# Layer 3's recurrence, router and experts: three stages one after the other, or one stage by tiles of eight steps

## What was changed

`gru`, `router` and `experts` go; one block, `back`, holds the gathers, the recurrence, the router and the experts.

- The gathers stay sixteen, but each tile of four is turned and added to `x` on its own, between steps. The loads of layer 3's weights, their scaling and the fp32r split of the up weights stand in `sorted_glu`, on the DMA queue and GpSimd.
- The recurrence's sigmoids are tanh of half the argument (0.5 is scaled into the weights); both gates are one tanh of 128 columns, and `h` holds twice the state. Input and video products go straight into the PSUM bank of a pair of steps, six matmuls of 128 columns for two steps.
- Twelve steps run alone (`ALONE`), the other twenty between the work units of the experts, two steps in three units (`event`).
- The router works by tile, between steps; gates go through DRAM by tile.
- The experts go tile by tile, 12 units each: two shared gate and up pairs, and eight experts. Up products keep three fp32r passes. Down products are one plain fp32 matmul; the cast and the subtraction that split the hidden activation go. The shared SiLU is a tanh, GELU stays.
- Every loop is written out.

```diff
-def gru(nc, x, h, d, S):
-def router(m, tag, tokens, d, S, gates_dram, mode, EG, logits, gT, rows, s_w, loads):
-def experts(nc, tag, tokens, resid, result, d, S, gates_dram, *, route, E, chunks, kind, act_fn, wcols,
...
+KINDS = ("g0", "u0", "g1", "u1") + tuple(range(8))
+PER_TILE = len(KINDS)
+SLOTS = NT * PER_TILE
+ALONE = 12
+def event(s, half):
+    p = 2 * s + half
+    if not 0 <= s or p % 3 == 2:
+        return None, None
+    i = p - p // 3
+    t = ALONE + i // 2
+    return (t, i % 2) if t < T else (None, None)
+def back(nc, x, h, d, S, out, W, pos, from_slot, s_stored, stored, gates_dram):
...
+            pool.wait_ge(s_stored, stored)
+            for g in range(G):
+                nc.gpsimd.indirect_dma_start(rows[:, g, :], None, from_slot, bass.IndirectOffsetOnAxis(pos[:, g:g + 1], 0)
+                                             ).then_inc(s_rows[g // 4], 16)
...
+            def gru_gates(t):                                           # TensorE
+                pe.wait_ge(s_h, t + 1)
+                recurrent(t, 1, state(t))
+                recurrent(t, 0, state(t)).then_inc(s_pre, 1)
+                pair = t // 2 + 1
+                if 2 * pair < T:
+                    if t % 2 == 0:
+                        input_video(pair)
+                    else:
+                        input_x(pair)
+                if t % STEPS == 0 and t > 0:
+                    logits(t // STEPS - 1)
+                if t % STEPS == 2 and t > STEPS:
+                    turn_gates(t // STEPS - 1)
+            def gru_candidate(t):
+                pe.wait_ge(s_rh, t + 1)
+                recurrent(t, 2, rh[:]).then_inc(s_pre, 1)
...
+            def up_step(w):
+                if i == 0:
+                    pe.wait_ge(s_tok, k + 1)
+                if w >= 3:
+                    pe.wait_ge(s_mul, w - 2)
+                nc.tensor.matmul(up[:, w % 3, :], left[0], right[0], start=True, stop=False)
+                nc.tensor.matmul(up[:, w % 3, :], left[0], right[1], start=False, stop=False)
+                nc.tensor.matmul(up[:, w % 3, :], left[1], right[0], start=False, stop=True).then_inc(s_up, 1)
+            def down_step(w):
+                if i in (0, 2):
+                    return
+                pe.wait_ge(s_mul, w + 1)
+                nc.tensor.matmul(y[:, k % 2, :], EW[:, col:col + P], hb[:, w % 3, :], start=i == 1, stop=i == PER_TILE - 1
+                                 ).then_inc(s_down, 1)
...
+            for t in range(ALONE):
+                gru_gates(t)
+                if t in (2, 4, 6):
+                    turn_rows(t // 2)
+                gru_candidate(t)
+            for w in range(2):
+                up_step(w)
+            for s in range(SLOTS):
+                if s == 30:
+                    logits(NT - 1)
+                if s == 32:
+                    turn_gates(NT - 1)
+                gru(event(s, 0))
+                if s + 2 < SLOTS:
+                    up_step(s + 2)
+                gru(event(s, 1))
+                down_step(s)
...
+            def gru_gates(t):                                           # ScalarE
+                act.wait_ge(s_pre, 2 * t + 1)
+                nc.scalar.activation(zr[:], ..., ACT.Tanh).then_inc(s_zr, 1)
...
+            for s in range(-1, SLOTS - 1):
+                gru(event(s, 0))
+                act_step(s + 1)
+                gru(event(s, 1))
...
+            def gru_gates(t):                                           # VectorE
+                dve.wait_ge(s_zr, t + 1)
+                stt(rh[:], zr[:, 1, :], 1.0, state(t), ALU.add, ALU.mult).then_inc(s_rh, 1)
+                stt(q[:], zr[:, 0, :], -1.0, state(t), ALU.add, ALU.mult).then_inc(s_own, 1)
+                if t % STEPS == 0 and t > 0:
+                    route_first(t // STEPS - 1)
+                if t % STEPS == 1 and t > STEPS:
+                    route_weights(t // STEPS - 1)
+            def gru_candidate(t):
+                dve.wait_ge(s_hh, t + 1)
+                stt(p_[:], zr[:, 0, :], 1.0, hh[:], ALU.add, ALU.mult).then_inc(s_own, 1)
+                dve.wait_ge(s_own, 2 * t + 2)
+                stt(h[:, t, :], q[:], -0.5, p_[:], ALU.mult, ALU.add).then_inc(s_h, 1)
+                ...
+            for s in range(-1, SLOTS):
+                if s == 30:
+                    route_first(NT - 1)
+                    route_second(NT - 1)
+                if s == 31:
+                    route_weights(NT - 1)
+                    route_gates(NT - 1)
+                if s == 32:
+                    tokens(NT - 1)
+                gru(event(s, 0))
+                if s + 1 < SLOTS:
+                    mul(s + 1)
+                gru(event(s, 1))
+                if s >= PER_TILE and s % PER_TILE == 0:
+                    take(s // PER_TILE - 1)
+            take(NT - 1)
```

More of the change, by code:

```diff
@@ L1329, in sorted_glu @@
         s_load = [m.sem(f"load{i}") for i in range(len(LOADS))]
-        s_turn, s_take, s_up, s_act, s_mul, s_flip, s_hid, s_down, s_yev, s_stored = (
-            m.sem(k) for k in ("turn", "take", "up", "act", "mul", "flip", "hid", "down", "yev", "stored"))
-        s_back = [m.sem(f"back{k}") for k in range(NT)]
+        s_turn, s_take, s_up, s_act, s_mul, s_flip, s_hid, s_down, s_yev = (
+            m.sem(k) for k in ("turn", "take", "up", "act", "mul", "flip", "hid", "down", "yev"))
+        s_gru, s_e3, s_ready = m.sem("gru"), m.sem("e3"), m.sem("ready")
         block = m.block()
@@ L1341, in _ @@
         def _(sp):
+            for dst, key in fetch[0]:
+                sp.dma_start(dst, d[key]).then_inc(s_gru, 16)
+            sp.dma_start(W["ew"][:, 0:6 * P], d["e3_sw"]).then_inc(s_e3, 16)
+            sp.dma_start(W["ew"][:, 6 * P:].rearrange("p (e c) -> p e c", e=8), d["e3_wp"].rearrange("e p c -> p e c")).then_inc(s_e3, 16)
             sp.wait_ge(s_put, 16 * G)
@@ L1356, in _ @@
                                              ).then_inc(s_put, 16)
[L1357 to L1360, removed]
+            link = S["pool_chain"].on(pool)
+            pool.wait_ge(s_gru, 16 * len(fetch[0]))
+            frac = W["frac"]
+            link(nc.gpsimd.memset(frac[:, 0:1], 0.5))
+            link(nc.gpsimd.memset(frac[:, 1:2], 0.25))
+            flat = lambda a: a[:].rearrange("p g o -> p (g o)")
+            for a_, n, f in ((flat(W["gw"]), 2 * P, 0), (flat(W["gu"]), 3 * P, 1), (flat(W["gc"]), 2 * P, 0), (W["gb"], 2, 0)):
+                link(nc.gpsimd.tensor_tensor(a_[:, 0:n], a_[:, 0:n], frac[:, f:f + 1].to_broadcast([P, n]), ALU.mult))
+            pool.wait_ge(s_e3, 32)
+            experts = W["ew"][:, 6 * P:].rearrange("p (e c) -> p e c", c=2 * P)
+            for n in range(6):
+                at = slice(n * PART, (n + 1) * PART)
+                src, high, low = W["ew"][:, at], W["whi"][:, at], W["wlo"][:, at]
+                if n >= 2:
+                    src = experts[:, 2 * (n - 2):2 * (n - 1), 0:P]
+                    high, low = (a_.rearrange("p (e c) -> p e c", e=2) for a_ in (high, low))
+                link(nc.gpsimd.tensor_copy(high, src))
+                link(nc.gpsimd.tensor_tensor(low, src, high.bitcast(F32), ALU.subtract))
+            nc.gpsimd.memset(frac[:, 0:1], 0.5).then_inc(s_ready, 1)
+            pool.wait_ge(s_ready, 1)
         @block.tensor
@@ L1428, in _ @@
                     flip_hidden(j)
[L1429 to L1433, removed]
         @block.scalar
@@ L1479, in _ @@
                     nc.vector.tensor_copy(yT[:, j - 2, :], y[:, (j - 2) % 2, 0:P]).then_inc(s_yev, 1)
[L1480 to L1483, removed]
-def gru(nc, x, h, d, S):
[L1490 to L1501, removed]
-        block = m.block()
+KINDS = ("g0", "u0", "g1", "u1") + tuple(range(8))
@@ new lines @@
+PER_TILE = len(KINDS)
[9 more added lines that the diff above has]
+def back(nc, x, h, d, S, out, W, pos, from_slot, s_stored, stored, gates_dram):
+    GW, U, CV, B, EW, WHI, WLO, RW, RB = (W[k] for k in ("gw", "gu", "gc", "gb", "ew", "whi", "wlo", "rw", "rb"))
+    with Memory(nc, "back") as m:
+        rows = m.sb("rows", [P, G, P])
+        vid, h0 = m.sb("vid", [P, 3, 2, N]), m.sb("h0", [P, N])
+        zr = m.sb("zr", [P, 2, N])
+        rh, hh, q, p_ = (m.sb(k, [P, N]) for k in ("rh", "hh", "q", "p"))
+        v = {k: m.sb(k, [P, 4, 8]) for k in ("value", "score", "eq", "one", "two", "masked", "gates")}
+        red = {k: m.sb(k, [P, 4]) for k in ("mx", "sum", "inv")}
+        turned = m.sb("turned", [32, 2, P])
+        gate = m.sb("gate", [P, 2, 8, TILE])
+        thi, tlo = m.sb("thi", [P, 2, TILE], F32R), m.sb("tlo", [P, 2, TILE], F32R)
+        a, hb = m.sb("a", [P, 3, TILE]), m.sb("hb", [P, 3, TILE])
+        warm = m.sb("warm", [P, 1])
+        up, y, rec, misc = m.ps("up", [P, 3, BANK]), m.ps("y", [P, 2, BANK]), m.ps("rec", [P, 2, BANK]), m.ps("misc", [P, BANK])
+        s_rows = [m.sem(f"rows{k}") for k in range(NT)]
+        s_v, s_vid, s_rowT, s_x, s_pre, s_zr, s_hh, s_rh, s_own, s_h = (
```

(252 more changed lines are left out.)

410 lines of the change are left out of this document (27 added, 383 removed).

## What the kernel has to compute

```python
def step(h, xs):                                   # _L3_cond_ref, h starts at 0
    xzt, xrt, xht = xs                             # x @ W_z, x @ W_r, x @ W of this step
    z = jax.nn.sigmoid(xzt + h @ U_z + vz)         # vz = video @ C_z + b_z, and so on
    r = jax.nn.sigmoid(xrt + h @ U_r + vr)
    hh = jnp.tanh(xht + r * h @ U + vh)
    h_new = (1.0 - z) * h + z * hh
    return (h_new, h_new)
...
shared_out = jax.nn.silu(xf @ sw1) * (xf @ sw3) @ sw2          # _L3_ffn_ref, xf: the GRU's states
s = jax.nn.sigmoid((xf @ router_w.T).astype(jnp.float32))
_, topk_idx = jax.lax.top_k(s + router_bias, TOP_K)
s_sel = jnp.take_along_axis(s, topk_idx, axis=1)
denom = s_sel.sum(axis=1, keepdims=True)
gates = jnp.where(denom > 1e-09, s_sel / (denom + 1e-09), 1.0 / TOP_K)
h = jax.nn.gelu(jnp.einsum('nd,edh->neh', xf, ew1), approximate=False)
y = jnp.einsum('neh,ehd->ned', h, ew2)
...                                                # x + shared_out + sum of gate * y
```

## The kernel as it stood

| | us |
|---|---|
| median of three runs | 895.67 |
| profiled execution: its own time | 896.01 |
| profiled execution: span from first to last instruction | 893.9 |
| gather of layer 2's rows begins | 682.24 |
| the recurrence's block begins (table load of its sigmoid) | 705.61 |
| last state of the recurrence written, begins | 802.39 |
| first load of the experts' block | 802.84 |
| store of the output begins | 889.45 |
| TensorE / VectorE / ScalarE / GpSimd busy over the span | 675.6 / 501.7 / 405.7 / 305.2 |

### Its profile

How to read it: one execution, slowest core, us unless ns; L and a number is a source line. 1 busy time by engine, 2 the same in 40 slices (tenths; PEclk the granted TensorE clock), 3 DMA queues, 4 the chain that set the end, 5 groups by cost and what they waited for, 6 DMA issues and landing times. The chain is left out here.

```text
span 893.9 us, 19835 instructions
## 1 busy us (share of the span) xinstructions
PE 675.6 (76%) x7808; PEld 510.5 (57%) x7808; DVE 501.7 (56%) x968; ACT 405.7 (45%) x804; POOL 305.2 (34%) x406
## 2 busy tenths in 40 slices
PE   4998799999998355999777755041994377766996
PEld 2656677777776255788676621041783246654785
DVE  4567788788666345453174349820331165455796
ACT  2667577768775225333183415210441013321784
POOL 5998248779400000431014426524003300003033
PEclk9999999999999668899989988555997585556999
DMA  5620250610000000200000044003011100003251
GB/s 196 157 90 1 63 175 2 141 48 2 1 1 1 28 7 4 96 0 1 1 8 3 0 135 151 0 15 99 14 36 44 51 1 0 0 1 118 115 212 47
DMA packets 25711, 46.19 MB, mean 52 GB/s; under 512 B 4432, under 2 KB 15696, under 8 KB 23984
## 3 DMA queue, kind: packets, MB, share of 16 engines
q1 hardware_dynamic: 24624, 43.22, 15.6%
q0 software_dynamic: 1024, 2.10, 0.8%
HBM read 40.06 MB, written 5.25 MB: 51 GB/s over the span
## 5 line engine op out<-in xcount | busy, mean ns | idle before, releaser
L541 DVE TENSOR_TENSOR front_hlo<-front_a,front_hhi 128x512 fp32r<-128x512 f32 x144 | 113.7, 790 | 53.4 <-ACT front_hhi L448 51.9
L441 ACT ACTIVATE front_a<-front_up,front_b 128x512 f32<-128x512 f32 x144 | 98.9, 687 | 34.4 <-PE front_up L296 26.0
L448 ACT CAST front_hhi<-front_a 128x512 fp32r<-128x512 f32 x144 | 88.0, 611 | 0.0
L294 PE MATMUL front_y<-front_hhi,front_whi 128*128 128x512 f32 x144 | 58.8, 408 | 10.9 <-DVE front_hlo L541 10.9
L294 PE MATMUL front_up<-front_thi,front_whi 128*128 128x512 f32 x144 | 63.0, 438 | 2.2 <-DVE front_tlo L496 2.2
L295 PE MATMUL front_up<-front_tlo,front_whi 128*128 128x512 f32 x144 | 57.7, 401 | 0.0
L296 PE MATMUL front_up<-front_thi,front_wlo 128*128 128x512 f32 x144 | 57.7, 400 | 0.0
L296 PE MATMUL front_y<-front_hhi,front_wlo 128*128 128x512 f32 x144 | 57.0, 396 | 0.0
L295 PE MATMUL front_y<-front_hlo,front_whi 128*128 128x512 f32 x144 | 56.9, 395 | 0.0
L975 POOL TENSOR_TENSOR down_hs<-kron_H,zero 128x512 f32<-128x512 f32 x16 | 21.1, 1323 | 81.6 <-SPq L62 56.6
L867 POOL TENSOR_TENSOR tables_space<-kron_rows,kron_cst 128x512 f32<-128x512 f32 x16 | 20.3, 1275 | 60.8 <-PE up_px L884 30.8
(11 more groups left out here) (340 smaller groups left out, 1784.9 us busy)
## 6 DMA issues: line engine op xcount, KB each, us to landing
front_gate<-gate_rows SPq DMA_DIRECT2D x8, 1024.0 KB, 15.1
e_gate<-gate_rows SPq DMA_DIRECT2D x8, 1024.0 KB, 5.8
front_raw<-in_e_w SPq DMA_DIRECT2D x9, 512.0 KB, 4.3
sorted_w<-in_e_wp SPq DMA_DIRECT2D x8, 544.0 KB, 8.0
front_raw<-in_k_tab SPq DMA_DIRECT2D x4, 1024.0 KB, 4.9
kdn_wdown<-in_k_wdown SPq DMA_DIRECT2D x1, 2048.0 KB, 9.0
by_slot<-sorted_empty SPq DMA_DIRECT2D x1, 1472.0 KB, 14.2
from_slot<-e_yT SPq DMA_DIRECT2D x5, 256.0 KB, 2.3
```

Of the source, the lines that this page charges most:

```text
L294: nc.tensor.matmul(out, left[0], right[0], start=start, stop=False)
L441: nc.scalar.activation(a[:, u % 3, :], up[:, u % 3, :], ACT.Gelu_apprx_tanh, bias=b1[:, u % UNITS:u % UNITS + 1]).then_inc(s_act, 1)
L448: nc.scalar.copy(hhi[:, u % 3, :], a[:, u % 3, :]).then_inc(s_hi, 1)
L541: tt(hlo[:, u % 3, :], a[:, u % 3, :], hhi[:, u % 3, :].bitcast(F32), ALU.subtract).then_inc(s_lo, 1)
```

## Expected

It took four engines working in order, not TensorE's 1.55 us a unit, to pace the merged stretch: lone steps end near 737 us, merged 84 to 821, then 29, 5 and 4 give 859 us, range 836 to 889.

## On the chip

New time over old: 0.9519, so faster.

The changed kernel takes 852.17 us (median of four, 848.24 to 856.0) against 895.37 us, the median of four runs of the kernel before, one more than in the table of the profile before: ratio 0.9519, 95% interval 0.9483 to 0.9555, 43 us faster. The prediction was 859 us. The profiled execution is the shortest of the four, 848.24 us.

The account below looks back on a forecast made before the run.

Parts of the forecast that it names:

- Step 0 starts near 692 us instead of 722: Start of layer 3's recurrence: step 0 can start when tile 0 is added, near 692 us instead of 722.
- Twelve lone steps at 3.1 us, with row adds and a router pass ended near 737: Steps run alone: about 3.1 us each; three row adds and first router pass, some 8 us; end near 737.
- The six input passes: Lone steps: six input passes of 128 columns, 1.4 us together, stand on TensorE ahead of the candidate product.
- A unit costs 1.55 us of TensorE; merged, 2.8 us, as four engines work in order: Experts: 1.55 us a unit; merged with twenty steps, thirty units at 2.8 us, 84 us, to 821.
- The cast and the subtraction fall away: Experts' work units: ScalarE's cast and VectorE's subtraction fall away; unit costs about what the six passes cost before.
- 18 units, the router's stall of 5 and 4 for the end, 38 us: After the recurrence: eighteen units 29 us, last tile's router stall 5, last add and store 4, to 859 us.
- The way to slower, clock 0.50 in the merged stretch: Merged stretch: waits keep TensorE at 0.50, passes double, some 175 us, end at 918; slower given 0.08.

## Looking back

### Why the prediction was right, and which step of it missed

The main cause of the 43 us is that twenty of the 32 recurrence steps run between the experts' products, where TensorE is busy and at its upper clock. With all 32 steps ahead of the experts and the rest of the change kept, the kernel took 889.8 us, ratio 0.9945: the gain shrinks to 5 us. In that kernel's profile the rest of the change nearly cancels against the kernel before: from the first gather to state 0 it is 33 us shorter and the experts are 12 us shorter, from the last state to the end; but the 32 steps are 38 us longer, in part because the change put passes that form the inputs into each step.

What the overlap hides is an estimate from the two profiles. The recurrence's 348 passes in steps 12 to 31 took 51.07 us alone, at granted clock 0.50, and 31.31 us between the experts' products, at 1.00; that is 20 us. The units filled some 17 us in which TensorE had stood idle. With two of the three input matmuls of each step moved behind the candidate product the kernel took 868.1 us without overlap and 842.4 with it, so overlap is then still worth 26 us instead of 38.

- *Step 0 starts near 692 us instead of 722.* Right on the start: its products with the state began at 691.64; before, they began at 725.35, 3 us later than said. The early start counts: with all four tiles' rows added before step 0 the kernel took 867.2 us, 17 us of the gain lost. In its profile state 0 came 16 us later after the first gather, and the lone steps, though without row adds, took 40.7 us instead of 38.1, with their granted clock at 0.51 by step 2.
- *Twelve lone steps at 3.1 us, with row adds and a router pass ended near 737.* This is the step that missed. No step took 3.1: without an insertion the first ones took 2.42 us at granted clock 1.00, the last one 3.53 at 0.50. The six input passes were put at 1.4 us; they took 0.94 at the upper clock and 1.65 at the lower. The sum was 5 us too long, the last lone state written at 732.1. The mechanism named, input passes ahead of the candidate product, is shown: in the last lone step the product waited 0.9 us behind them, and with two of the three input matmuls moved behind it twenty lone steps at clock 0.50 took 10.6 us less. In the changed kernel the same move gave 842.4 us, 10 us less; there most of the saving lies in the first lone steps, whose clock was higher too, 0.95 instead of 0.78.
- *A unit costs 1.55 us of TensorE; merged, 2.8 us, as four engines work in order.* The sizes are right: two successive routed units began their down products at 835.79 and 837.34, and 30 units with 20 steps took 80.1 us, 2.67 each. The reason is not what the trace shows: TensorE was busy 77.68 of the 80.11 us, and what stands between the units is the recurrence's own passes, 31.31 us. So the 2.8 was near in part by luck. And 1.55 us is more than the six fp32r passes of 0.22 us that it was set equal to; two of the twelve units of a tile have no down product at all.
- *The cast and the subtraction fall away.* They did, but this is not shown to be where the time came from: with the down products split into three fp32r passes again the kernel took 855.1 us, which the intervals do not tell from 852.2.
- *18 units, the router's stall of 5 and 4 for the end, 38 us.* 34.3 measured; 18 units at 1.55 us are 27.9, not the 29 in that sum. TensorE was busy 2.46 of the 5 us in which VectorE routed the last tile, and VectorE's products with the gates waited 3.6 us in two waits for gates from DRAM.
- *The way to slower, clock 0.50 in the merged stretch.* It did not happen: the granted clock was 1.00 from 740 us to the end of that stretch. (Its 175 us from 737 end at 912, not at the 918 given.) The kernel without overlap stood at 0.50 from 720 us to the end of its steps at 807; by the estimate above the clock is about half of what it lost.

What remains open: why the lone steps hold the upper clock in one kernel and lose it at once in another; whether the plain fp32 product helps a little or not at all; and what the earlier loads, the router by tile and the experts tile by tile are worth, as none of them was undone by itself.

On ScalarE, tanh and GELU alternate through the whole stage behind a single table load of 1.28 us; before, the two stages had three loads of 1.28 us each. The Trainium skill, ScalarE: Activation LUTs, section "Table sets: the hidden batching unit", says that tables are loaded as sets and that calls should be batched by set, not by function. The trace agrees: the stage has no second load.

### What to carry to other kernels

Put a chain of short dependent steps between independent dense products: here this hid 38 us of a recurrence, or 26 once its input passes stood in a better place. Without it the earlier start was nearly used up by steps that had themselves become slower. In such a chain, place the passes that do not depend on the step where TensorE waits for another engine, some ahead of the second product and some behind it, and size them at both clocks: six passes were 0.94 us at the upper clock, 1.65 at the lower. Before crediting a cheaper operation, put the old one back: here a saved cast and subtraction made no difference clear of the intervals.

### What the runs showed of the hardware

In the kernel without overlap and with inputs later the granted clock stayed at 0.50, the lower level, in a stretch whose records show TensorE busy throughout, and was at 0.98 once the units ran (busy time by stretch; the ends of matmuls are modelled):

```profile
730.00:740.00 10.00, 10.00 (x63) 8.15 (x63) 2.56 (x14) 1.70 (x7) 0.00 (x0) 0.50 0.40 102
...
800.00:820.00 20.00, 20.00 (x66) 12.32 (x65) 10.33 (x16) 7.17 (x12) 0.00 (x0) 0.98 0.20 55
```

Two successive passes of a plain fp32 product of 512 columns took 0.86 us at clock 1.00 (a unit's 1.55 less three fp32r passes of 0.23), about four times one fp32r pass. The Trainium skill, FP8 and Floating Point Precision, section "TensorE Precision Notes", states four passes through the array for true fp32; the records show two per matmul, and their time agrees with four. So the exact product cost TensorE some 0.2 us more per unit than three fp32r passes.
